# Pair pass of a graph network: weighted edges as the stationary operand, the 64 weight columns moving

## The chip, the cores and the metric

One core of a Trainium2 chip. The metric is the time of one execution on the device in microseconds; three runs of the kernel before took 6227.4, 6231.18 and 6233.44 us, median 6231.18. Every profile shows one execution: the times of its instructions on TensorE (PE, with its weight loads as PEld), VectorE (DVE), ScalarE (ACT), GpSimd (POOL) and SyncE (SP), and the clock that was granted to TensorE.

## The reference, cut to what matters

3125 nodes with 64 features, 103125 edges. Four layers, each with a layer norm and a relu ahead and its result added to x. The change touches the last one:

```python
p1 = jnp.tanh(p @ pp_W + pp_b)                          # nodes x 64
pair = jnp.concatenate([p1[idx_i], p1[idx_j]], axis=-1)  # edges x 128
h = pair @ pi_W1 + pi_b1                                 # edges x 64
h = (h @ pi_W2).reshape(-1, H, N_BASIS)                  # edges x 64 x 8
i1 = jnp.einsum('ecb,eb->ec', h, basis)                  # basis: 8 numbers of each edge
i2 = jnp.tanh(i1 @ ii_W + ii_b)                          # edges x 64
return p.at[idx_i].add(i2)
```

The kernel has multiplied the weights of the two linear maps ahead: with h the 64 hidden features of an edge and b its eight basis numbers, i2 = tanh(sum over basis and hidden of b * h * w_z + ii_b), a contraction over 8 x 64 = 512 products.

## The kernel before, in words

The pair pass is `slot_pairs`, the last stage but one. The edges are sorted by target node into 98 windows of 32 nodes; a window has 9 tiles of 128 edge slots, worked in 3 groups of 3 tiles (384 edges). So there are 294 groups, k = 0 to 293, and window w = k // 3. All the tensors that matter lie with features on the partitions and the 384 edges of the group as columns, in fp32 where nothing else is said.

For each group:

- POOL fetches the far end's table rows of each tile by indirect DMA (L3341), four windows ahead.
- PE turns one-hot rows and split basis of the edges (bf16) into columns (`turn_edges`, L3357 and L3358), ACT copies both out (L3449, L3450).
- PE makes the hidden features of the 384 edges in `h_ps` (`features`: L3373, a transpose of the fetched rows, plus L3375, the near node's row by one-hot product); the 64 features stand twice, on partitions 0 to 63 and 64 to 127. ACT copies them out (L3456).
- PE replicates two basis numbers at a time over the two halves of the partitions (`replicate`, L3384, four per group, into three banks in turn). DVE multiplies each with the hidden features into `z[:, k % 2, r, :]` (`weigh`, L3529): the weighted edges, four blocks r (c in the contraction) of 128 partitions x 384 edges.
- `contract` (L3395): for each of the four blocks and each half of a tile's edges, `w_z` (128 rows x 64 columns) is the stationary operand and 192 columns of z move. The result `y_ps` has 64 output features of the first half of each tile on partitions 0 to 63 and those of the second half on partitions 64 to 127, 192 columns.
- ACT takes the Tanh of it into `i2t`, the bias as a column (L3462). PE turns it back so that edges stand on the partitions (`turn_back`, L3408: six products with the identity of 64x64), and ACT copies the result into `i2` (`take_i2`, L3468).
- `aggregate` (L3422) adds `i2` into the window's 32 nodes, the one-hot rows being the stationary operand; DVE copies the sum out once a window (L3533).

DVE also prepares the next window's one-hot tables and the split of its basis numbers into three bf16 parts, one job after each group's products: `make_hot3` (L3491) after the first group, `split_basis` (L3512 to L3520, five steps in turn) after the second, `make_hot` (L3498) after the third. The transposes of a window's first group need the first two of them.

Each engine works its queue strictly in the order written. PE's order in iteration k is: features(k), turn_back(k - 2), turn_edges(k + 1), replications 0 to 2 of group k, contract(k - 1), aggregate(k - 2), replication 3 of group k. ACT's is: hidden features of k, take_i2(k - 2), the copies of turn_edges(k + 1), Tanh of k - 1.

Two earlier places of the kernel are needed for comparison, both with fp32 operands. `node_tables` (L582 and L585) multiplies 125 nodes as stationary operand with tables of weights as moving one, and adds a bias by a product of a row of ones with the bias row; for the pair pass (`slot_uv`) a tile is two products L582 of 64 columns and one bias product. L1990 and L1992 make two columns of every 125 nodes in the same way. L1899 builds dense matrices, 128 weight columns and 250 moving ones.

Of the kernel before, what the change touches and what calls it, by code (L numbers as in the profile page):

```python
# [34 lines left out]
ACT = mybir.ActivationFunctionType  # L35
AX_X = mybir.AxisListType.X

P = 128
N = 3125
E = 103125  # L40
D = 64
# [31 lines left out]
GROUPS = 3  # L73
GG = GTILES // GROUPS
# [3164 lines left out]
def slot_pairs(core, got):  # L3239
# [18 lines left out]
    with Stage(nc, "slot") as st:  # L3258
# [8 lines left out]
        bas = st.sb("bas", [P, 2, GC], BF16)  # L3267
        hid = st.sb("hid", [P, 2, GC])
        z = st.sb("z", [P, 2, 4, GC])
        i2t = st.sb("i2t", [P, 2, GG * D])  # L3270
        i2 = st.sb("i2", [P, 2, GG, D])
        third = st.sb("third", [P, SIDE])
        half = st.sb("half", [P, P])
# [2 lines left out]
        y = st.sb("y", [GW, GWINS, D])  # L3276
        rep = [st.bank(f"rep{r}")[:, 0:GC] for r in range(3)]
        h_ps = st.bank("h")[:, 0:GC]
        tr = st.bank("tr", BF16)
        y_ps = st.bank("y")[:, 0:GG * D]  # L3280
        turn_ps = st.bank("turn")[:, 0:GG * D].rearrange("p (i c) -> p i c", i=GG)
        out_ps = st.bank("out")[0:GW, 0:D]
        rec_in = [st.sem(f"rec_in{i}") for i in range(RECS)]
        near_in = [st.sem(f"near_in{i}") for i in range(RINGS)]
        rows_got, base = core.rows_got, list(core.rows_sofar)
        for w in range(GWINS):
            core.rows_sofar[w % AHEAD] += 16 * GTILES
        (step, hot3_set, split_set, hot_set, tr_done, tr_taken, h_done, hid_set, rep_done, z_set, y_done, i2t_set, turned,
         i2_set, summed, out_done, stored, loaded) = (
            st.sem(n) for n in ("step", "hot3_set", "split_set", "hot_set", "tr_done", "tr_taken", "h_done", "hid_set",  # L3290
                                "rep_done", "z_set", "y_done", "i2t_set", "turned", "i2_set", "summed", "out_done", "stored",
                                "loaded"))

        def blocks(i):
# [3 lines left out]
        with nc.Block() as block:  # L3298
# [46 lines left out]
            @block.tensor  # L3345
            def _(pe):
                def turn_edges(k):

                    w, g = k // GROUPS, k % GROUPS
                    if g == 0:  # L3350
                        pe.wait_ge(hot3_set, w + 1)
                        pe.wait_ge(split_set, w + 1)
                    if k >= 1:
                        pe.wait_ge(tr_taken, k)
                    for i in range(GG):
                        t, cols = g * GG + i, slice(i * P, (i + 1) * P)
                        pe.transpose(tr[0:SIDE, cols], hot3[:, w % 2, t, :], core.identb[:, :])  # L3357
                        mm = pe.transpose(tr[:, 512 + i * P:512 + (i + 1) * P],  # L3358
                                          split[:, w % 2, t, :, :].rearrange("p r s -> p (r s)"), core.identb[:, :])
                    mm.then_inc(tr_done, 1)  # L3360

                def features(k):

                    w, g = k // GROUPS, k % GROUPS
                    if g == 0:
                        pe.wait_ge(rows_got[w % AHEAD], base[w % AHEAD] + (w // AHEAD + 1) * 16 * GTILES)
                        pe.wait_ge(near_in[w % RINGS], (w // RINGS + 1) * 16)
                    pe.wait_ge(tr_taken, k + 1)
                    if k >= 1:
                        pe.wait_ge(hid_set, k)  # L3370
                    for i in range(GG):
                        cols = slice(i * P, (i + 1) * P)
                        pe.matmul(h_ps[:, cols], far[:, w % AHEAD, g * GG + i, :], core.ident[:, :], start=True, stop=False,  # L3373
                                  is_transpose=True)
                        mm = pe.matmul(h_ps[:, cols], near[:, w % RINGS, :], spread[:, k % 2, cols], start=False, stop=True)  # L3375
                    mm.then_inc(h_done, 1)

                def replicate(k, rs):

                    for r in rs:  # L3380
                        n = 4 * k + r
                        if n >= 3:
                            pe.wait_ge(z_set, n - 2)
                        pe.matmul(rep[n % 3], pick[r * GW:(r + 1) * GW, :], bas[r * GW:(r + 1) * GW, k % 2, :], start=True,  # L3384
                                  stop=True).then_inc(rep_done, 1)

                def contract(k):

                    pe.wait_ge(z_set, 4 * (k + 1))
                    if k >= 1:  # L3390
                        pe.wait_ge(i2t_set, k)
                    for c in range(4):
                        of = z[:, k % 2, c, :].rearrange("p (i a e) -> p a i e", i=GG, a=2)
                        for a_ in range(2):
                            mm = pe.matmul(y_ps[a_ * D:(a_ + 1) * D, :], core.w_z[:, c, :], of[:, a_], start=(c == 0),  # L3395
                                           stop=(c == 3))
                    mm.then_inc(y_done, 1)

                def turn_back(k):

                    w, g = k // GROUPS, k % GROUPS
                    pe.wait_ge(i2t_set, k + 1)
                    if k >= 1:
                        pe.wait_ge(i2_set, k)
                    for i in range(GG):
                        for a_ in range(2):
                            rows = slice(a_ * D, (a_ + 1) * D)
                            mm = pe.matmul(turn_ps[rows, i, :], i2t[rows, k % 2, i * D:(i + 1) * D], core.ident[rows, rows],  # L3408
                                           start=True, stop=True)
                    mm.then_inc(turned, 1)  # L3410

                def aggregate(k):

                    w, g = k // GROUPS, k % GROUPS
                    pe.wait_ge(i2_set, k + 1)
                    if g == 0:
                        pe.wait_ge(hot_set, w + 1)
                        if w >= 1:
                            pe.wait_ge(out_done, w)
                    for i in range(GG):  # L3420
                        t = g * GG + i
                        mm = pe.matmul(out_ps, hot[:, w % 2, t, :], i2[:, k % 2, i, :], start=(t == 0), stop=(t == GTILES - 1))  # L3422
                    mm.then_inc(summed, 1)

                pe.wait_ge(step, 10)
                turn_edges(0)
                for k in range(KS + 2):
                    if k < KS:
                        features(k)
                    if k >= 2:  # L3430
                        turn_back(k - 2)
                    if k + 1 < KS:
                        turn_edges(k + 1)
                    if k < KS:
                        replicate(k, range(3))
                    if 1 <= k <= KS:
                        contract(k - 1)
                    if k >= 2:
                        aggregate(k - 2)
                    if k < KS:  # L3440
                        replicate(k, range(3, 4))

            @block.scalar
            def _(act):
                def take_edges(k):
                    act.wait_ge(tr_done, k + 1)
                    if k >= 2:
                        act.wait_ge(rep_done, 4 * (k - 1))
                    act.copy(spread[:, k % 2, :], tr[0:SIDE, 0:GC])  # L3449
                    act.copy(bas[:, k % 2, :], tr[:, 512:512 + GC]).then_inc(tr_taken, 1)  # L3450

                def take_hid(k):
                    act.wait_ge(h_done, k + 1)
                    if k >= 2:
                        act.wait_ge(z_set, 4 * (k - 1))
                    act.copy(hid[:, k % 2, :], h_ps).then_inc(hid_set, 1)  # L3456

                def tanh(k):
                    act.wait_ge(y_done, k + 1)
                    if k >= 2:  # L3460
                        act.wait_ge(turned, k - 1)
                    act.activation(i2t[:, k % 2, :], y_ps, ACT.Tanh, bias=core.b_ii_col[:, 0:1]).then_inc(i2t_set, 1)  # L3462

                def take_i2(k):
                    act.wait_ge(turned, k + 1)
                    if k >= 2:
                        act.wait_ge(summed, k - 1)
                    act.copy(i2[:, k % 2, :, :], turn_ps).then_inc(i2_set, 1)  # L3468

                take_edges(0)  # L3470
                for k in range(KS + 2):
                    if k < KS:
                        take_hid(k)
                    if k >= 2:
                        take_i2(k - 2)
                    if k + 1 < KS:
                        take_edges(k + 1)
                    if 1 <= k <= KS:
                        tanh(k - 1)
# [167 lines left out]
```

## Time and profile before

| | |
|---|---|
| median of 3 runs | 6231.18 us |
| the profiled execution | 6241.26 us, its span 6239.4 us |
| mean granted clock of PE | 0.824 |
| PE | 4633.2 us, 74% of the span |
| PE's weight loads | 3107.3 us, 50% |
| POOL | 4092.2 us, 66% |
| DVE | 3080.1 us, 49% |
| ACT | 1797.2 us, 29% |
| L3395, the contraction: matmuls | x4704, 448.5 us busy, 333 ns each |
| L3408, the turn back: matmuls | x3528, 166.0 us busy, 226 ns each |

The span runs from the first to the last instruction. An engine's busy time is the union of its instructions. Matmuls overlap: one takes 0.2 to 0.4 us from start to end, but the next one starts long before that end, so the pace of a row of matmuls is read from start to start. In the timeline a run of equal instructions stands in one row, with its count behind an x. The clock is a share of 2.4 GHz; it has two levels, 1.00 and 0.50 (1.2 GHz), and a value between is a mean over a stretch in which it changed.

### The profile page before, as it was taken

How to read it: one execution, taken by the hardware profiler on the slowest of the kernel's cores; microseconds unless marked ns; L12 is line 12 of the kernel's file. 1: busy time of each engine (PE TensorE's matmuls, PEld its weight loads, DVE VectorE, ACT ScalarE, POOL GpSimd, SP SyncE). 2: the span in 40 equal slices, each digit the busy share in tenths (PEclk: the TensorE clock that was granted, in tenths of full speed). 3: DMA queues.
4: the chain of work that ended last, by engine and by line, in shares of the span. 5: the costliest groups of instructions: out<-in, count | busy, mean ns of one | idle time of the engine just before them, and what ended most of it. 6: DMA issues, size and time to landing. Idle time of an engine off the chain costs nothing. (4 is left out here: it accounts for less than half of the span.)

```text
span 6239.4 us, 107329 instructions
## 1 busy us (share of the span) xinstructions
PE 4633.2 (74%) x41206; PEld 3107.3 (50%) x41206; DVE 3080.1 (49%) x6008; ACT 1797.2 (29%) x4764; POOL 4092.2 (66%) x3669
## 2 busy tenths in 40 slices
PE   1777499983888888747777775787830299999997
PEld 1666388862555555512222222665720266666665
DVE  3444399962666666412222223784110266666665
ACT  0000144442444444411111111121010144444443
POOL 0224299977777777667777774687067777777773
PEclk9999799977999999955555555787955699999999
DMA  3000144334555555332222222234920122212211
GB/s 82 11 2 3 35 147 146 141 105 117 138 136 138 138 138 138 84 57 52 59 57 57 58 55 48 103 116 173 376 31 4 25 58 54 56 53 55 54 53 40
DMA packets 327063, 529.55 MB, mean 85 GB/s; under 512 B 195966, under 2 KB 226748, under 8 KB 310406
## 3 DMA queue, kind: packets, MB, share of 16 engines
q0 software_dynamic: 128512, 213.37, 15.3%
q1 hardware_dynamic: 196663, 308.81, 15.3%
q8 instruction: 327, 5.36, 0.4%
q14 instruction: 175, 1.43, 0.1%
q10 hardware_dynamic: 1386, 0.58, 0.0%
HBM read 411.46 MB, written 110.39 MB: 84 GB/s over the span
## 5 line engine op out<-in xcount | busy, mean ns | idle before, releaser
L216 POOL DMA_INDIRECT edge_rows<-edge_rec,slot x825 | 1014.3, 1229 | 729.2 <-issue 362.9
L3341 POOL DMA_INDIRECT slot_far<-far_rows,slot_rec x882 | 890.6, 1010 | 353.7 <-issue 246.7
L2655 POOL DMA_INDIRECT one_src_rows<-one_rows,win_src x882 | 860.1, 975 | 296.9 <-issue 268.7
L2355 POOL DMA_INDIRECT head_src_rows<-head_rows,win_src x882 | 840.6, 953 | 276.2 <-issue 256.7
L3529 DVE TENSOR_TENSOR slot_z<-slot_ps_rep,slot_hid 128x384 f32<-128x384 f32 x1176 | 601.2, 553 | 421.6 <-PE slot_ps_rep L3384 421.6
L1899 PE MATMUL dense_ps_made<-dense_cell,dense_row 128*128 128x250 f32 x2500 | 547.8, 377 | 23.7 <-POOL dense_cell L1882 14.5
L1899 PEld LDWEIGHTS dense_ps_made<-dense_cell,dense_row 128*128 128x128 f32 x2500 | 468.0, 190 | 103.3 <-ACT dense_full L1913 35.1
L2375 PE MATMUL head_ps_m<-ident,head_src_rows 128*128 128x128 f32 x1764 | 358.8, 289 | 206.5 <-DMA head_src_rows<-head_rows,win_src 204.9
L2506 DVE TENSOR_TENSOR head_pos<-head_ps_m,head_small 128x384 f32<-128x384 f32 x588 | 300.4, 553 | 362.9 <-ACT head_small L2454 347.4
L3395 PE MATMUL slot_ps_y<-slot_z,w_z 128*64 128x192 f32 x4704 | 448.5, 333 | 0.2 <-DVE slot_z L3529 0.2
L3357 PE MATMUL slot_ps_tr<-identb,slot_hot 128*96 128x128 bf16 x882 | 139.0, 229 | 401.1 <-DVE slot_split L3520 335.2
L2674 PE MATMUL one_ps_m<-ident,one_src_rows 128*128 128x128 f32 x294 | 139.8, 475 | 362.5 <-DMA one_src_rows<-one_rows,win_src 362.5
L2375 PEld LDWEIGHTS head_ps_m<-ident,head_src_rows 128*128 128x128 f32 x1764 | 254.8, 144 | 280.1 <-DMA head_src_rows<-head_rows,win_src 252.1
L2777 DVE TENSOR_TENSOR one_pos<-one_ps_m,one_small 128x384 f32<-128x384 f32 x98 | 54.7, 558 | 641.1 <-ACT one_small L2742 634.5
L2454 ACT ACTIVATE head_small<-head_ps_m 128x384 f32<-128x384 f32 x588 | 254.6, 484 | 387.7 <-PE head_ps_m L2377 387.6
L3395 PEld LDWEIGHTS slot_ps_y<-slot_z,w_z 128*64 128x64 f32 x4704 | 312.5, 137 | 84.6 <-issue 50.9
L2377 PE MATMUL head_ps_m<-head_spread,head_xr 96*128 96x128 bf16 x1764 | 327.5, 224 | 0.0
L3357 PEld LDWEIGHTS slot_ps_tr<-identb,slot_hot 128*96 128x96 bf16 x882 | 98.2, 122 | 425.0 <-DVE slot_rest L3518 335.4
L1882 POOL TENSOR_TENSOR dense_cell<-dense_same,dense_weight 128x1250 f32<-128x1250 f32 x125 | 285.0, 2280 | 21.5 <-DVE dense_same L1858 18.3
L2021 PE MATMUL soft_ps_flat<-soft_share,soft_aug 125*65 125x125 f32 x1250 | 287.7, 406 | 0.9 <-POOL soft_share L1983 0.9
L3142 DVE TENSOR_TENSOR slots_hot<-iota_row,slots_own 125x294 bf16<-125x294 f32 x275 | 127.9, 466 | 300.6 <-PE slots_ps_run L3125 300.6
L3449 ACT COPY slot_spread<-slot_ps_tr 96x384 bf16<-96x384 bf16 x294 | 139.7, 475 | 445.0 <-PE slot_ps_tr L3358 403.0
(353 smaller groups left out, 9887.8 us busy)
## 6 DMA issues: line engine op xcount, KB each, us to landing
gcn_share<-dense_ew SPq DMA_DIRECT2D x50, 1562.5 KB, 14.6
dense_ew<-dense_full SPq DMA_DIRECT2D x25, 1562.5 KB, 5.3
dense_rel<-dense_full SPq DMA_DIRECT2D x25, 1562.5 KB, 9.4
soft_share<-dense_rel SPq DMA_DIRECT2D x25, 1562.5 KB, 6.7
head_rel_b<-win_rel SPq DMA_DIRECT2D x98, 288.0 KB
one_rel_b<-win_rel SPq DMA_DIRECT2D x98, 288.0 KB, 3.5
head_src_rows<-head_rows,win_src POOLq DMA_INDIRECT x882
one_src_rows<-one_rows,win_src POOLq DMA_INDIRECT x882
```

The lines of the kernel that those rows point to most:

```text
L216: pool.indirect_dma_start(self.edge_rows, bass.IndirectOffsetOnAxis(ap=self.slot[:, t:t + 1], axis=0), self.edge_rec[:, t, :], None, bound ...
L1882: pool.tensor_tensor(cell[n % SLOTS][:, :, :, 1, :], same[:, n % 2, :, :, :], weight[:, c % 2, :, g * WN:(g + 1) * WN].unsqueeze(3).to_bro ...
L1899: mm = pe.matmul(made[w], row[r][:, half, w, :], cell[r][:, half, w, :, :], start=(half == 0), stop=(half == 1))
L2021: mm = pe.matmul(flat_ps[c % 2], aug[:, t, :], share[0:ET, c % RINGS, :, t], start=(t == 0), stop=(t == NT - 1))
L2355: pool.indirect_dma_start(src_rows[:, s, t, :], None, rows, bass.IndirectOffsetOnAxis(ap=core.win_src[:, w, t:t + 1], axis=0)).then_inc(ro ...
L2375: pe.matmul(to, src_rows[:, r, t, 1 + c * (P + 1):(c + 1) * (P + 1)], core.ident[:, :], start=True, stop=False, is_transpose=True)
L2377: mm = pe.matmul(to, xr[:, s, c * P:(c + 1) * P], spread[0:96, s, t * P:(t + 1) * P], start=False, stop=True)
L2506: last = v.tensor_tensor(pos[:, k % 2, c, :], m_ps[k % 2][c], small[:, k % 2, c, :], ALU.max)
L2655: pool.indirect_dma_start(src_rows[:, s, t, :], None, core.one_rows[t % GROUPS % 2], bass.IndirectOffsetOnAxis(ap=core.win_src[:, w, t:t + ...
L3341: pool.indirect_dma_start(far[:, s, t, :], None, core.far_rows, bass.IndirectOffsetOnAxis(ap=rec[:, w % RECS, t, 0:1], axis=0)).then_inc(r ...
L3395: mm = pe.matmul(y_ps[a_ * D:(a_ + 1) * D, :], core.w_z[:, c, :], of[:, a_], start=(c == 0), stop=(c == 3))
L3529: v.tensor_tensor(z[:, k % 2, r, :], rep[(4 * k + r) % 3], hid[:, k % 2, :], ALU.mult).then_inc(z_set, 1)
```

## The change

The roles in `contract` are exchanged. For each of the three tiles of a group and each block c, the 128 weighted edges of the tile are the stationary operand (128 rows x 128 columns) and `w_z[:, c, :]` moves with its 64 columns. The result has edges on the partitions, as `i2` needs it: `y_ps` becomes two banks of 128 x 3 x 64, used in turn. The bias is added by a product of a row of ones (1 row x 128 columns) with the bias row (64 columns), first of each tile. The Tanh writes `i2` directly. `turn_back`, `take_i2`, `i2t` and their two semaphores are gone.

```diff
                 def contract(k):
                     pe.wait_ge(z_set, 4 * (k + 1))
-                    if k >= 1:
-                        pe.wait_ge(i2t_set, k)
-                    for c in range(4):
-                        of = z[:, k % 2, c, :].rearrange("p (i a e) -> p a i e", i=GG, a=2)
-                        for a_ in range(2):
-                            mm = pe.matmul(y_ps[a_ * D:(a_ + 1) * D, :], core.w_z[:, c, :], of[:, a_], start=(c == 0),
-                                           stop=(c == 3))
+                    if k >= 2:
+                        pe.wait_ge(i2_set, k - 1)
+                    for i in range(GG):
+                        pe.matmul(y_ps[k % 2][:, i, :], core.ones[0:1, :], core.b_ii[0:1, :], start=True, stop=False,
+                                  skip_group_check=True)
+                        for c in range(4):
+                            mm = pe.matmul(y_ps[k % 2][:, i, :], z[:, k % 2, c, i * P:(i + 1) * P], core.w_z[:, c, :],
+                                           start=False, stop=(c == 3), skip_group_check=True)
                     mm.then_inc(y_done, 1)
-                def turn_back(k):
-                    pe.wait_ge(i2t_set, k + 1)
-                    if k >= 1:
-                        pe.wait_ge(i2_set, k)
-                    for i in range(GG):
-                        for a_ in range(2):
-                            rows = slice(a_ * D, (a_ + 1) * D)
-                            mm = pe.matmul(turn_ps[rows, i, :], i2t[rows, k % 2, i * D:(i + 1) * D], core.ident[rows, rows],
-                                           start=True, stop=True)
-                    mm.then_inc(turned, 1)
...
                 for k in range(KS + 2):
                     if k < KS:
                         features(k)
-                    if k >= 2:
-                        turn_back(k - 2)
...
                 def tanh(k):
                     act.wait_ge(y_done, k + 1)
                     if k >= 2:
-                        act.wait_ge(turned, k - 1)
-                    act.activation(i2t[:, k % 2, :], y_ps, ACT.Tanh, bias=core.b_ii_col[:, 0:1]).then_inc(i2t_set, 1)
-                def take_i2(k):
-                    act.wait_ge(turned, k + 1)
-                    if k >= 2:
                         act.wait_ge(summed, k - 1)
-                    act.copy(i2[:, k % 2, :, :], turn_ps).then_inc(i2_set, 1)
+                    act.activation(i2[:, k % 2, :, :], y_ps[k % 2], ACT.Tanh).then_inc(i2_set, 1)
...
                     if k < KS:
                         take_hid(k)
-                    if k >= 2:
-                        take_i2(k - 2)
```

## Rows read from the trace of the kernel before

**Rows 1.** Busy us (instructions) of each engine, PEclk, DMA share, GB/s: the whole pass.
```profile
4944.20:6214.00 1269.80, 1201.33 (x14694) 848.18 (x14694) 839.77 (x1953) 608.37 (x1468) 880.32 (x872) 1.00 0.20 53
```

**Rows 2.** Timeline, PE in the pass: start us, us from start to end, instruction, [idle before].
```profile
5406.78 0.23 PE L3357 MATMUL slot_ps_tr<-identb,slot_hot 128*96 128x128 bf16 x1 [0.68 <-issue]
...
5409.39 0.33 PE L3384 MATMUL slot_ps_rep<-slot_bas,slot_pick 32*128 32x384 bf16 x1
5409.66 0.33 PE L3373 MATMUL slot_ps_h<-ident,slot_far 128*128 128x128 f32 x1
...
5410.32 0.56 PE L3408 MATMUL slot_ps_turn<-ident,slot_i2t 64*64 64x64 f32 x12
5410.81 0.26 PE L3357 MATMUL slot_ps_tr<-identb,slot_hot 128*96 128x128 bf16 x1
...
5411.55 1.52 PE L3395 MATMUL slot_ps_y<-slot_z,w_z 128*64 128x192 f32 x16
5413.00 0.52 PE L3422 MATMUL slot_ps_out<-slot_i,slot_hot 128*32 128x64 f32 x6
5413.46 0.33 PE L3384 MATMUL slot_ps_rep<-slot_bas,slot_pick 32*128 32x384 bf16 x1
```

**Rows 3.** Timeline, DVE at the same place.
```profile
5404.98 0.56 DVE L3529 TENSOR_TENSOR slot_z<-slot_ps_rep,slot_hid 128x384 f32<-128x384 f32 x1 [0.59 <-PE slot_ps_rep L3384]
...
5406.48 0.20 DVE L3520 CAST slot_split<-slot_rest 128x72 bf16<-128x72 f32 x1
...
5409.76 0.56 DVE L3529 TENSOR_TENSOR slot_z<-slot_ps_rep,slot_hid 128x384 f32<-128x384 f32 x1 [0.59 <-PE slot_ps_rep L3384]
```

**Rows 4.** Groups of instructions by line: count, busy us, mean ns, idle before.
```profile
L3395 PEld LDWEIGHTS slot_ps_y<-slot_z,w_z 128*64 128x64 f32 x4704 | 312.5, 137 | 84.6 <-issue 50.9 <-DVE slot_z L3529 0.3
```

**Rows 5.** Timeline, PE in the tables of an earlier stage, full clock.
```profile
2637.92 1.21 PE L582 MATMUL tab_win_ps_res<-w_gat,heads_t 128*125 128x130 f32 x8 [0.20 <-DVE tab_win_rest L608]
```

**Rows 6.** Timeline, PE with two moving columns, full clock.
```profile
3893.59 0.37 PE L1992 MATMUL soft_ps_first<-b_rel,ones 1*125 1x2 f32 x2
3893.89 0.38 PE L1990 MATMUL soft_ps_first<-w_rel,h_t 64*125 64x2 f32 x2
```

**Rows 7.** Timeline, PE in the tables of the pair pass, half clock.
```profile
4580.69 1.10 PE L582 MATMUL slot_uv_ps_res<-w_pair,slot_p 64*125 64x64 f32 x4
4581.72 0.68 PE L585 MATMUL slot_uv_ps_res<-b_pair,ones 1*125 1x64 f32 x2
4582.33 1.10 PE L582 MATMUL slot_uv_ps_res<-w_pair,slot_p 64*125 64x64 f32 x4
```

**Rows 8.** Busy time of each engine and PEclk (columns as in rows 1), five stretches.
```profile
2626.00:2628.00 2.00, 1.79 (x13) 1.41 (x12) 0.83 (x5) 1.36 (x9) 1.70 (x2) 0.99 0.11 4
...
3893.00:3897.00 4.00, 3.69 (x22) 3.56 (x22) 0.00 (x0) 1.28 (x1) 1.58 (x2) 0.85 0.67 207
3897.00:3901.00 4.00, 4.00 (x18) 3.87 (x17) 0.00 (x0) 0.00 (x0) 0.00 (x0) 0.50 1.01 431
...
4559.40:4599.00 39.60, 39.60 (x147) 33.98 (x146) 8.77 (x47) 13.90 (x95) 31.67 (x27) 0.50 0.36 46
...
4950.00:4954.00 4.00, 4.00 (x25) 2.49 (x23) 2.21 (x6) 0.90 (x3) 3.09 (x4) 0.51 0.19 49
```

**Rows 9.** Timeline, PE in the first groups of the pass, half clock.
```profile
4947.73 0.47 PE L3373 MATMUL slot_ps_h<-ident,slot_far 128*128 128x128 f32 x1
...
4948.74 0.31 PE L3357 MATMUL slot_ps_tr<-identb,slot_hot 128*96 128x128 bf16 x1
...
4949.95 2.83 PE L3395 MATMUL slot_ps_y<-slot_z,w_z 128*64 128x192 f32 x16
4952.71 0.50 PE L3384 MATMUL slot_ps_rep<-slot_bas,slot_pick 32*128 32x384 bf16 x1
4953.14 0.47 PE L3373 MATMUL slot_ps_h<-ident,slot_far 128*128 128x128 f32 x1
```

**Rows 10.** Timeline, PE in the dense build, full clock.
```profile
1099.64 4.59 PE L1899 MATMUL dense_ps_made<-dense_cell,dense_row 128*128 128x250 f32 x21
```

More of the change, by code:

```diff
@@ L3269, in slot_pairs @@
         z = st.sb("z", [P, 2, 4, GC])
-        i2t = st.sb("i2t", [P, 2, GG * D])
         i2 = st.sb("i2", [P, 2, GG, D])
@@ L3279, in slot_pairs @@
         tr = st.bank("tr", BF16)
-        y_ps = st.bank("y")[:, 0:GG * D]
-        turn_ps = st.bank("turn")[:, 0:GG * D].rearrange("p (i c) -> p i c", i=GG)
+        y_ps = [st.bank(f"y{i}")[:, 0:GG * D].rearrange("p (i c) -> p i c", i=GG) for i in range(2)]
         out_ps = st.bank("out")[0:GW, 0:D]
@@ L3287, in slot_pairs @@
             core.rows_sofar[w % AHEAD] += 16 * GTILES
-        (step, hot3_set, split_set, hot_set, tr_done, tr_taken, h_done, hid_set, rep_done, z_set, y_done, i2t_set, turned,
+        (step, hot3_set, split_set, hot_set, tr_done, tr_taken, h_done, hid_set, rep_done, z_set, y_done,
          i2_set, summed, out_done, stored, loaded) = (
             st.sem(n) for n in ("step", "hot3_set", "split_set", "hot_set", "tr_done", "tr_taken", "h_done", "hid_set",
-                                "rep_done", "z_set", "y_done", "i2t_set", "turned", "i2_set", "summed", "out_done", "stored",
+                                "rep_done", "z_set", "y_done", "i2_set", "summed", "out_done", "stored",
                                 "loaded"))
@@ L3389, in contract @@
                     pe.wait_ge(z_set, 4 * (k + 1))
-                    if k >= 1:
-                        pe.wait_ge(i2t_set, k)
-                    for c in range(4):
-                        of = z[:, k % 2, c, :].rearrange("p (i a e) -> p a i e", i=GG, a=2)
-                        for a_ in range(2):
-                            mm = pe.matmul(y_ps[a_ * D:(a_ + 1) * D, :], core.w_z[:, c, :], of[:, a_], start=(c == 0),
-                                           stop=(c == 3))
-                    mm.then_inc(y_done, 1)
-                def turn_back(k):
-                    w, g = k // GROUPS, k % GROUPS
-                    pe.wait_ge(i2t_set, k + 1)
-                    if k >= 1:
-                        pe.wait_ge(i2_set, k)
-                    for i in range(GG):
-                        for a_ in range(2):
-                            rows = slice(a_ * D, (a_ + 1) * D)
-                            mm = pe.matmul(turn_ps[rows, i, :], i2t[rows, k % 2, i * D:(i + 1) * D], core.ident[rows, rows],
-                                           start=True, stop=True)
-                    mm.then_inc(turned, 1)
+                    if k >= 2:
[6 more added lines that the diff above has]
+                                           start=False, stop=(c == 3), skip_group_check=True)
+                    mm.then_inc(y_done, 1)
                 def aggregate(k):
```

## The prediction

> **What bounds the kernel now.** I read the page's list of engines and its 40 slices first: PE is the busiest engine, and the last quarter of the span is the pair pass. Then the busy time of that pass, from the first features to the last aggregation [rows 1]: of 1269.8 us PE works 1201.3, POOL 880.3, DVE 839.8, ACT 608.4, at a granted clock of 1.00 (2.4 GHz). PE sets the pace. These are 294 groups (98 windows of three), 4.32 us each.
>
> Then PE in order of time [rows 2], start to start: features (L3373, L3375) 0.66, turn back (L3408, twelve instructions) 0.49, edge transposes and three replications 0.74, contraction (L3395, sixteen) 1.45, aggregation 0.46, fourth replication 0.27: 4.07 us. One group in three takes 4.78 by DVE's products (5404.98 to 5409.76 [rows 3]): before its transposes PE stood 0.68. DVE makes the last product of the group before and then the five steps of the basis split, the last of which ends at 5406.68; the transposes start at 5406.78. As a product starts 0.37 after its replication (5409.39 and 5409.76), the way from the fourth replication to those transposes is 2.17 us, whatever PE has to do meanwhile. (2 x 4.07 + 4.78)/3 = 4.31 agrees with 4.32.
>
> **The change, part by part.** *Removed on PE:* turn back 0.49 and the old contraction 1.45, 1.94 us a group, all on the path. *Removed on ACT:* a copy; ACT is idle half the time [rows 1], so it is worth nothing. Aggregation still waits for a Tanh of the iteration before, long done. With y in two banks the contraction's wait goes to a Tanh one iteration further back; nothing is queued behind it that would wait.
>
> *Added on PE:* for each of three tiles one bias product (one row) and four products with 128 weight columns and 64 moving ones. An fp32 product is two instructions here, each with its load (4704 loads of L3395 for 294 x 8 products [rows 4]): 3 x 5 x 2 = 30 pairs of load and matmul, instead of 16 + 12. The new ones load 128 columns and move 64; the old ones loaded 64 and moved 192.
>
> The load sets their pace. L582 with 125 weight columns and 130 moving, at full clock, is eight in 1.21 us, at most 0.28 of it the last one's tail [rows 5]: 0.133 each. With two moving columns [rows 6] a pair starts every 0.30, 0.150 each, a change of the row count (64 to 1) with every pair included. One stage has almost the new shape: 125 weight columns, 64 moving, fp32, and a one-row bias product in turn with it [rows 7]. There a tile of four L582 and two L585 takes 1.64 us (4580.69 to 4582.33), and four L582 alone 1.03; with a tail of 0.41 taken off 1.10 one is 0.23, and the two changes of row count cost the remaining 0.26. This is at half clock (0.50, 1.2 GHz).
> At full clock 30 x 0.133 = 3.99 and 30 x 0.150 = 4.50 are the ends; I take 4.42, 0.133 each and half of the 0.26 for each tile, rounded up by 0.01 a tile. At half clock a tile of ten is 1.64 + 4 x 0.23 = 2.56, three are 7.68, and 128 columns in place of 125 add 2% of it: 7.82. The ends are 6.9 (30 x 0.23) and 8.1 (another 0.1 a tile for the changes between 128 rows and 1).
>
> The Trainium skill, "TensorE: Matmul & The Clock Gate", section "LDWEIGHTS (loading the stationary operand)", puts a load at columns/1.2 ns, 107 ns for 128 columns. The rows give more, 133 at full clock, and decide; by the page the time at full clock would be about 6650, still slower than before.
>
> *The clock* is the larger term. The table stage of rows 7 keeps PE busy in all 39.6 of 39.6 us and has clock 0.50 throughout [rows 8]. In the stage of rows 6 it was 0.85 over 3893 to 3897 and 0.50 over the next 4 us: PE was busy in all of these 4 us and did nothing but load 125 columns for each two that moved. Against that, L582 with 130 columns moving on 128 rows rose to 0.99 in 2626 to 2628 [rows 8]. And the pair pass itself begins at half clock (0.51 over 4950 to 4954 [rows 8]) and left it behind 2.76 us of the old contraction [rows 9], whose columns move almost without a break. So before it rose PE moved columns on many rows; stretches in which it mostly loads weights, or works on few rows, stand at half clock though PE looks busy. L1899, 21 of 250 columns in 4.59 us [rows 10], gives 0.84 to 0.87 ns a column, so 64 columns move for 54 ns of each 133: the array moves in 40% of the new contraction, which is two thirds of the group. The pass starts at half clock, and the row nearest in shape (rows 7) stayed there. That one has 64 rows and one, the new one 128 and one: here I choose, and am least sure.
>
> *Sum at half clock.* From the pass's own first groups [rows 9]: features 4947.73 to 4948.74, 1.01; transposes and three replications to 4949.95, 1.21; fourth replication 0.43. Aggregation has no row there: these grew by 1.5 to 1.6 and the old contraction by 1.9, so 0.46 becomes 0.70 to 0.87, taken 0.80. With 7.82 that is 11.27. On DVE's side the 2.17 grow by 0.17 (a replication takes 0.50 instead of 0.33); PE arrives after 0.43 + 1.01 = 1.44 and waits 0.90 once a window, 0.30 a group. (11.27 + 0.30) x 294 = 3402, against 1269: +2133. The profiled execution took 6241.3, its span 6239.4; 6241 + 2133 = 8374, and as the median of the runs is 10 us below that execution: **8360 us**. POOL's 880 us lie in 3402 and bound nothing; what follows the pass is the same.
>
> **The rivals.**
> (a) *Full clock holds.* In this kernel: 128-row weights keep the clock where L582 (rows 8) and the old pass kept it. A group is 4.07 - 1.94 + 4.42 = 6.55, and DVE's chain shows more, as turn back no longer fills it: 2.17 - 0.27 - 0.66 = 1.24 a window, 0.41 a group. 6.96 x 294 = 2046, +777: about 7010; with 3.99 or 4.50 it is 6880 to 7030. Against it: the stages of rows 6 and 7 had no gaps either and stood at 0.50. The Trainium skill is for it: on the same page, section "HAM oscillation — how this bites in real kernels", idle gaps between bursts are what takes the clock down, and this stream has hardly any.
> (b) *The clock swings:* transposes, features and aggregation raise it, the next contraction drops it. For it: that remainder is two to three us in a row of dense work. Between the two others, 7100 to 8100.
> (c) *Faster: the loads hide.* Were loads of 128 columns hidden fully behind the moves, one instruction would cost 54 to 56 ns; 30 of them 1.68, against the 1.94 removed. A group is then 3.81 + 0.41, 0.1 x 294 = 30 us are won: 6200. It decides from a pace below 65 ns on; nothing with 125 weight columns comes oftener than every 133.
>
> **How the numbers follow.** Half clock 0.60 (own range 8090 to 8450, with 6.9 and 8.1), full clock 0.25, swinging 0.12, faster 0.02, no difference 0.01. A measurement of this kernel can tell 0.2%, 12 us, from nothing; the first three lie far above. The range has to span them: 6960 to 8430.
>
> **What would show it.** The granted clock of the pass: 0.50 for the forecast, 1.00 for (a), between for (b). The new products, 8820 matmuls: a mean near 0.41 us, loads near 0.33 at half clock (rows 7 have 0.41 as tail); near 0.24 and 0.19 at full. From the contraction's start to the aggregation: 7.8 or 4.4 us. The wait of the transposes, once a window: 0.9 or 1.2. PE busy in over 90% of the pass in all cases. The forecast is wrong in its main term if the clock is 1.00, and in its mechanism if 30 pairs take less than 3.9 us.

## The result and the profile after

The changed kernel takes 8192.12 us (median of 4 runs, 8191.72 to 8193.92) against 6232.31 of the kernel before beside it (4 runs): the ratio is 1.3144, with a 95% interval of 1.3121 to 1.3167. Forecast were 8360 us, in 6960 to 8430.

Two lines of the page after, PE's busy tenths and its granted clock in 40 slices of the longer span (8190.5 us):

```profile
PE   3775997688887577776787308999999999999998
PEclk9999997899999555555789555555555555555555
```

The pair pass begins in the 25th slice: from there to the end PE is busy 8 or 9 tenths and the clock stands at 5 tenths. The busy time of each engine over the pass, in the columns of [rows 1], which it answers (the pass begins 6 us sooner here, at 4938.4, and the row leaves those out):

```profile
4944.20:8166.00 3221.80, 3152.45 (x15251) 2658.72 (x15250) 836.35 (x1948) 485.03 (x1170) 823.59 (x868) 0.50 0.08 21
```

3221.8 us instead of 1269.8, at 0.50 instead of 1.00: all of the difference lies here. PE is busy in 98% of it, POOL in a quarter. The timeline of PE for one group, in the columns of [rows 2]. After the change features are L3371 and L3373, transposes L3355, replications L3382, the bias product L3391, the four products L3394, aggregation L3408:

```profile
5600.38 0.31 PE L3355 MATMUL slot_ps_tr<-identb,slot_hot 128*96 128x128 bf16 x1
...
5601.16 0.50 PE L3382 MATMUL slot_ps_rep<-slot_bas,slot_pick 32*128 32x384 bf16 x3
5601.45 0.52 PE L3391 MATMUL slot_ps_y<-b_ii,ones 1*128 1x64 f32 x2
5601.90 1.97 PE L3394 MATMUL slot_ps_y<-w_z,slot_z 128*128 128x64 f32 x8
5603.80 0.69 PE L3391 MATMUL slot_ps_y<-b_ii,ones 1*128 1x64 f32 x2
5604.42 1.97 PE L3394 MATMUL slot_ps_y<-w_z,slot_z 128*128 128x64 f32 x8
5606.32 0.69 PE L3391 MATMUL slot_ps_y<-b_ii,ones 1*128 1x64 f32 x2
5606.93 1.97 PE L3394 MATMUL slot_ps_y<-w_z,slot_z 128*128 128x64 f32 x8
5608.83 0.85 PE L3408 MATMUL slot_ps_out<-slot_i,slot_hot 128*32 128x64 f32 x6
5609.61 0.50 PE L3382 MATMUL slot_ps_rep<-slot_bas,slot_pick 32*128 32x384 bf16 x1
5610.04 0.47 PE L3371 MATMUL slot_ps_h<-ident,slot_far 128*128 128x128 f32 x1
...
5611.95 0.31 PE L3355 MATMUL slot_ps_tr<-identb,slot_hot 128*96 128x128 bf16 x1 [0.69 <-issue]
```

The contraction runs from 5601.45 to 5608.83, 7.38 us, where turn back and the old one took 0.49 and 1.45 [rows 2]. A tile is 2.52 us (5603.80 to 5606.32): 0.62 until its first L3394 and 1.90 for eight of them; the first tile of a group takes 2.35 (5601.45 to 5603.80). Once a window the transposes still wait. The groups of the new products by line, the columns of [rows 4]:

```profile
L3394 PE MATMUL slot_ps_y<-w_z,slot_z 128*128 128x64 f32 x7056 | 1736.2, 428 | 0.0
L3394 PEld LDWEIGHTS slot_ps_y<-w_z,slot_z 128*128 128x128 f32 x7056 | 1570.4, 327 | 103.7
L3391 PE MATMUL slot_ps_y<-b_ii,ones 1*128 1x64 f32 x1764 | 556.7, 417 | 0.7 <-DVE slot_z L3505 0.7
```

7056 + 1764 = 8820 matmuls, the loads 0.327 us each and the matmuls 0.42, the durations of half clock.

### The profile page after: what moved, and what is told of

The parts are those of the page before. It is cut to its first block and busy times, and to the rows that moved or that the text cites. A ratio compares the mean times of both kernels' runs of the same rounds, so it can differ in the third digit from the quotient of the medians.

```text
span 8190.5 us, 107625 instructions
## 1 busy us (share of the span) xinstructions
PE 6582.5 (80%) x41794; PEld 4914.8 (60%) x41794; DVE 3078.3 (38%) x6008; ACT 1674.5 (20%) x4470; POOL 4032.5 (49%) x3669
## 3 DMA queue, kind: packets, MB, share of 16 engines
q14 instruction: 170, 1.39, 0.1%
## 5 line engine op out<-in xcount | busy, mean ns | idle before, releaser
L3339 POOL DMA_INDIRECT slot_far<-far_rows,slot_rec x882 | 838.4, 951 | 2269.4 <-DMA slot_rec<-edge_rows 2029.2
L3394 PE MATMUL slot_ps_y<-w_z,slot_z 128*128 128x64 f32 x7056 | 1736.2, 428 | 0.0
L3394 PEld LDWEIGHTS slot_ps_y<-w_z,slot_z 128*128 128x128 f32 x7056 | 1570.4, 327 | 103.7
L3391 PE MATMUL slot_ps_y<-b_ii,ones 1*128 1x64 f32 x1764 | 556.7, 417 | 0.7 <-DVE slot_z L3505 0.7
L3355 PE MATMUL slot_ps_tr<-identb,slot_hot 128*96 128x128 bf16 x882 | 217.5, 313 | 401.4 <-DVE slot_split L3496 334.5
L3391 PEld LDWEIGHTS slot_ps_y<-b_ii,ones 1*128 1x128 f32 x1764 | 474.8, 309 | 70.3 <-DVE slot_z L3505 1.1
L3446 ACT ACTIVATE slot_i<-slot_ps_y 128x192 f32<-128x192 f32 x294 | 97.0, 330 | 2008.1 <-PE slot_ps_y L3394 2008.1
L3355 PEld LDWEIGHTS slot_ps_tr<-identb,slot_hot 128*96 128x96 bf16 x882 | 172.3, 197 | 447.1 <-DVE slot_rest L3494 334.7
L3371 PE MATMUL slot_ps_h<-ident,slot_far 128*128 128x128 f32 x882 | 327.6, 439 | 8.7 <-DMA slot_far<-far_rows,slot_rec 8.7
L2674 PEld LDWEIGHTS one_ps_m<-ident,one_src_rows 128*128 128x128 f32 x294 | 53.9, 183 | 414.2 <-DMA one_src_rows<-one_rows,win_src 391.1
```

Source lines behind the costliest of these rows:

```text
L3339: pool.indirect_dma_start(far[:, s, t, :], None, core.far_rows, bass.IndirectOffsetOnAxis(ap=rec[:, w % RECS, t, 0:1], axis=0)).then_inc(r ...
L3391: pe.matmul(y_ps[k % 2][:, i, :], core.ones[0:1, :], core.b_ii[0:1, :], start=True, stop=False, skip_group_check=True)
L3394: mm = pe.matmul(y_ps[k % 2][:, i, :], z[:, k % 2, c, i * P:(i + 1) * P], core.w_z[:, c, :], start=False, stop=(c == 3), skip_group_check= ...
```

## The experiments

Where the number of runs is not given, a time is from a single run and has no interval. What is read from such runs is the clock, paces in the timeline, and differences of more than a hundred microseconds.

### What sets the clock: columns moved

The first kernel moves 128 columns where the changed one moves 64, behind the same loads. `w2` is `w_z` with 64 more columns behind each block's, `b2` the same for the bias; only the first 64 columns of the result are used.

```diff
-                        pe.matmul(y_ps[k % 2][:, i, :], core.ones[0:1, :], core.b_ii[0:1, :], start=True, stop=False,
+                        n = WIDE_N if True else D        # WIDE_N = 128
+                        pe.matmul(y_ps[k % 2][:, i, 0:n], core.ones[0:1, :], b2[:, 0:n], start=True, stop=False,
...
-                            mm = pe.matmul(y_ps[k % 2][:, i, :], z[:, k % 2, c, i * P:(i + 1) * P], core.w_z[:, c, :],
+                            mm = pe.matmul(y_ps[k % 2][:, i, 0:n], z[:, k % 2, c, i * P:(i + 1) * P], w2[:, c, 0:n],
```

> The products move 128 columns instead of 64 (the block's 64 weight columns and 64 columns once more); the loads, their number and their order are those of the changed kernel, the extra columns are not used. Theory C (columns moving on many rows keep the clock up, time spent in loads does not): the clock is 1.00 in the pass, a pair costs the 0.133 us of its load, the contraction 4.0 to 4.5 us instead of 7.4, a group 6.6 to 7.0 us instead of 10.96, and the kernel takes 6900 to 7050 us: twice the columns, and over 1100 us faster. Rival L (a series of 128-column fp32 loads keeps the clock at half, whatever moves): the clock stays 0.50, 128 columns in two passes are about 0.213 us and hide in the load's 0.22, 8190 us and up to 50 more.

It took 7056.16 us (4 runs; ratio to before 1.1312, interval 1.1293 to 1.1331): twice the columns, and 1136 us less than the changed kernel. That is 6 us above the range given, and the clock was not quite 1.00. One contraction in the timeline, then two stretches in the columns of [rows 1]:

```profile
5603.14 0.38 PE L3396 MATMUL slot_ps_y<-slot_b,ones 1*128 1x128 f32 x2
5603.45 1.16 PE L3399 MATMUL slot_ps_y<-slot_w,slot_z 128*128 128x128 f32 x8
...
5607.55 0.52 PE L3413 MATMUL slot_ps_out<-slot_i,slot_hot 128*32 128x64 f32 x6
...
4968.00:7000.00 2032.00, 1919.30 (x14955) 1558.24 (x14954) 815.65 (x1919) 460.72 (x1151) 808.75 (x851) 0.95 0.13 33
...
5064.20:5074.00 9.80, 9.80 (x43) 7.99 (x44) 2.29 (x5) 0.70 (x2) 7.44 (x8) 0.50 0.18 47
```

The contraction takes 4.41 us (5603.14 to 5607.55). The clock came up at 4968 and is 0.95 on average from there on, because it falls 21 times in the pass, for 10 us each (5064 to 5074 is the first). Rival L, the loads themselves, is out: they are all still there.

The falls do not come just anywhere. PE around the first of them:

```profile
5063.17 0.23 PE L3359 MATMUL slot_ps_tr<-identb,slot_hot 128*96 128x128 bf16 x1 [1.18 <-issue]
...
5064.13 2.08 PE L3399 MATMUL slot_ps_y<-slot_w,slot_z 128*128 128x128 f32 x8
```

Each of the 21 came 0.7 to 1.0 us after PE had stood 1.17 to 1.18 us in the once-a-window wait for VectorE. Most of these waits were not followed by a fall, so the wait alone does not decide it. The kernels further below that have no such wait did not lose full clock once they had it, until the pass ended.

The second kernel uses `n = WIDE_N if k < KS // 2 else D`, so it changes back to 64 columns in the middle.

> As the run with 128 moving columns in the first 147 groups, then 64 columns as in the changed kernel. Theory C: clock 1.00 in the first half and 0.50 from a few us behind the switch on; near the mean of both, 7550 to 7650 us. Rival S (the clock only stays where the pass found it: at half because it began at half): 1.00 to the end, 6950 to 7050 us. Rival L: 0.50 throughout, 8190 us.

7618 us. The first group with 64 columns starts its contraction at 5984.95. The clock around that:

```profile
5984.90:5988.70 3.80, 3.80 (x31) 3.46 (x29) 1.90 (x4) 0.87 (x3) 0.00 (x0) 1.00 0.08 22
5988.80:7560.00 1571.20, 1538.30 (x7449) 1297.05 (x7449) 409.37 (x956) 237.75 (x573) 383.83 (x405) 0.50 0.08 20
```

It fell at 5988.7, inside that first contraction, though PE was busy in all 3.8 us and had no gap, and did not come back in 1571 us; the last wait before it had ended at 5971.74, 17 us earlier. So the changed kernel is not slow only because it began at half clock (rival S): from full clock it falls to half within 4 us of the first 64-column contraction's start. In those 3.8 us at full clock, a tile of ten took 1.39 us:

```profile
5984.95 0.33 PE L3396 MATMUL slot_ps_y<-slot_b,ones 1*128 1x64 f32 x2
5985.20 1.10 PE L3399 MATMUL slot_ps_y<-slot_w,slot_z 128*128 128x64 f32 x8
5986.24 0.43 PE L3396 MATMUL slot_ps_y<-slot_b,ones 1*128 1x64 f32 x2
...
5987.63 0.43 PE L3396 MATMUL slot_ps_y<-slot_b,ones 1*128 1x64 f32 x2
```

### Rows count as well

The run with 128 columns again, with half the rows: `z[0:D, ...]` and `w2[0:D, c, 0:n]` in the four products.

> As the run with 128 moving columns (7056 us, mostly at full clock), but the four products of a tile use only the first 64 of 128 rows, so half of each sum is left out; loads of 128 columns, moves of 128 columns, counts and order stay. Theory R (columns count for the clock by how many rows they move on): the clock stays 0.50 and the time is near the changed kernel's, 8100 to 8250 us. Rival K (only columns count): 0.91 in the pass as in that run, 7056 us.

8380 us, and the pass at half clock:

```profile
5000.00:8000.00 3000.00, 2941.16 (x13465) 2339.65 (x13464) 740.34 (x1725) 430.17 (x1036) 735.94 (x781) 0.50 0.08 20
```

The same number of loads and moved columns as in the 7056 us kernel (whose clock in the pass was 0.95, not the 0.91 named above); only the rows are halved, in the loads and in the moves alike. The rows weigh in, and rival K is out. Which of the two halvings did it, this run does not separate; that it is the moves, as theory R has it, is argued from the runs in which the loads stayed and the moves changed. This also answers why the stage of [rows 7], 64 rows and 64 columns, could be no full proof for 128 rows. The time lies 130 us above the range given, as a tile takes 2.72 us, 0.2 more than with 64 columns on 128 rows. A tile of 128 columns on 128 rows takes the same 2.7 us in the half-clock stretches of the 7056 us kernel: at half clock the longer moves show.

### Rising and holding

A filler was put ahead of each tile of the changed kernel: `for _ in range(2): pe.matmul(h_ps, core.identb[:, :], bas[:, (k + 1) % 2, :], start=True, stop=True)`, after a wait on `hid_set` that is long fulfilled.

> The changed kernel with its 64 moving columns, and ahead of each tile's products two bf16 products with 128 rows and 384 moving columns into a bank that is free then; their results are overwritten. Theory C: the clock rises to 1.00; the six fillers cost 6 x 0.16 = 0.96 us a group, the 30 pairs stand at 0.133 and their changes of rows, 4.0 to 4.5 together; a group is 7.6 to 8.0 us and the kernel 7200 to 7330 us, so added work makes it some 900 us faster. Rival L: the clock stays 0.50, the fillers cost 6 x 0.32 = 1.92 us a group, 565 us in all, 8755 us.

8877 us, 0.50 in the pass: the fillers bought nothing, and cost 685 us, 120 more than the rival's 565. The group's contraction with its fillers takes 9.57 us instead of 7.38, and begins 0.14 later behind the replications; 2.33 times 294 is 685:

```profile
5608.36 0.50 PE L3382 MATMUL slot_ps_rep<-slot_bas,slot_pick 32*128 32x384 bf16 x3
5608.79 0.82 PE L3395 MATMUL slot_ps_h<-slot_bas,identb 128*128 128x384 bf16 x2
...
5618.36 0.85 PE L3413 MATMUL slot_ps_out<-slot_i,slot_hot 128*32 128x64 f32 x6
```

Theory C as stated there fell. I had asked of a pass at half clock what I had worked out for one at full clock. Three more kernels asked whether rising and holding differ, all with VectorE's jobs in an early order (next part), so that no wait disturbs the pass. The first two differ in nothing but the first 20 groups: 96 columns throughout, and `n = WIDE_N if k < 20 else 96`. The third uses 128 columns in the first 20 groups and then exactly what had failed, 64 columns with two fillers.

> The changed kernel with 96 moving columns and VectorE's jobs in the early order. Theory H (getting from half to full clock takes denser work than holding full clock): the pass begins at half clock and stays there, 7.38 us for the contraction as with 64 columns, the once-a-window wait of 0.87 us gone: 8190 - 85 = about 8105 us. Rival M (the clock follows the present mix alone, and 96 columns are enough as 128 were): 1.00 and 6850 to 6950 us.

> As the run with 96 columns throughout, but the first 20 groups move 128 and so bring the clock up. From group 20 on the two kernels run the same instructions. Theory H: the clock is 1.00 to the end, the contraction 4.4 us, a group 6.5 us, 6850 to 6950 us, 1200 us less than its twin. Rival M: the same time and the same clock as its twin within 30 us.

> The first 20 groups move 128 columns; from then on 64 columns with the two bf16 fillers of 384 columns ahead of each tile, which did not raise the clock from half in the earlier run (8877 us); VectorE's jobs in the early order. Theory H: what could not raise the clock can hold it, 1.00 to the end; the 30 pairs with 64 moving columns take 4.0 to 4.5 us at full clock, the fillers 0.96, a group 7.4 to 7.6 us, 7100 to 7200 us. Rival M: the clock falls back behind group 20 and it takes 8650 to 8850 us.

The pass of the 96-column kernel (first two rows), of its twin (next two), and the middle of the one with fillers:

```profile
4944.20:5499.70 555.50, 555.50 (x2629) 458.92 (x2628) 144.55 (x336) 83.77 (x202) 163.34 (x172) 0.50 0.09 23
5499.90:6984.00 1484.10, 1483.45 (x12567) 1249.61 (x12567) 678.10 (x1603) 376.98 (x965) 699.92 (x693) 1.00 0.14 37
```

```profile
4944.20:4988.70 44.50, 44.50 (x205) 35.76 (x204) 11.79 (x30) 6.66 (x16) 30.08 (x32) 0.50 0.19 50
4988.80:6770.00 1781.20, 1780.06 (x15059) 1496.98 (x15057) 810.91 (x1919) 451.62 (x1155) 847.22 (x837) 1.00 0.14 37
```

```profile
5800.00:6900.00 1100.00, 1092.41 (x8670) 817.94 (x8670) 417.68 (x995) 233.13 (x597) 451.58 (x449) 1.00 0.12 31
```

The filler kernel took 7136 us: the fillers and products that stood at half clock for 3900 us hold full clock to the end here. The two kernels differ by 1741 us, and in two things, the first 20 groups and the early order. The run that had failed still waited 0.69 us once a window, and no run has its stream in the early order from the start. So this pair agrees with theory H, but it does not exclude that the waits kept the clock down.

The 96-column pair differs in the first 20 groups alone. The 96-column kernel took 7021 us, 1084 less than expected: it stood at half clock for 565 us with an unchanged mix and no wait, and then rose by itself and held full clock. Its twin took 6798, 52 below its range; the 224 us between them (1200 were expected) lie in the stretches at half clock (565 and 49 us from the first features on, of which the rows show 555.5 and 44.5). So one mix was found at either level, each for hundreds of microseconds, and which one went with what had run before: the core of H. But I had placed 96 columns on the wrong side, and each kernel was seen in one execution. What let the first one rise just then, no run shows. That the moment varies by itself is seen in the two runs that begin with 128 columns and the old order: with the same instructions the clock came up at 4968.5, 27 us after the start of the pass, in one and at 4954.5, 15 us after it, in the other, where these two stretches stand:

```profile
4952.00:4954.00 2.00, 2.00 (x11) 1.32 (x10) 0.60 (x2) 0.33 (x1) 1.70 (x2) 0.50 0.25 66
...
4956.00:4958.00 2.00, 2.00 (x15) 1.64 (x15) 1.49 (x3) 0.60 (x2) 1.63 (x2) 1.00 0.39 95
```

### The wait on VectorE

In the kernel before, turn back and its copy were left out; the aggregation sums the unturned result.

```diff
-                    if k >= 2:
-                        turn_back(k - 2)
...
-                    act.activation(i2t[:, k % 2, :], y_ps, ACT.Tanh, bias=core.b_ii_col[:, 0:1]).then_inc(i2t_set, 1)
+                    act.activation(i2[:, k % 2, :, :].rearrange("p i c -> p (i c)"), y_ps, ACT.Tanh,
+                                   bias=core.b_ii_col[:, 0:1]).then_inc(i2_set, 1)
```

> The kernel before with the turn back and its copy on ScalarE left out; the Tanh writes its result, unturned, where the copy did, so the aggregation sums other numbers. Theory W (VectorE's basis split sets one group in three, so that taking work from PE there only lengthens the wait): 0.49 us are won in two of three groups, nothing in the third, 196 x 0.49 = 96 us: about 6135 us, the wait of the transposes once a window 1.2 instead of 0.7 us. Rival (all of it counts): 294 x 0.49 = 144, 6088 us.

6176.22 us (4 runs, ratio 0.9898, interval 0.9882 to 0.9915): 61 us won, less than either case. Rows of it from PE's and DVE's timeline and of the whole pass:

```profile
5603.10 0.23 PE L3357 MATMUL slot_ps_tr<-identb,slot_hot 128*96 128x128 bf16 x1 [1.41 <-issue]
...
5602.05 0.43 DVE L3513 CAST slot_split<-slot_rest 128x72 bf16<-128x72 f32 x1
...
4944.20:6160.00 1215.80, 1076.37 (x11148) 750.02 (x11146) 848.42 (x1950) 494.25 (x1171) 852.91 (x869) 0.95 0.21 55
```

The wait grew from 0.68 to 1.41, more than the turn back's 0.49, and ate all that was won in that group, as theory W says. Two things came on top. A cast of the split took 0.43 us instead of 0.20 (0.39 on average) and made DVE's chain longer, some 19 us over 98 windows; why is open. And the clock was 0.95 in the pass instead of 1.00: it fell 31 times for 3.4 us, each time 0.2 to 1.3 us after a wait of 1.2 to 1.4 us. In the kernel before, with a wait of 0.68, it never fell within the pass. By the 1.5 to 1.6 of the prediction's comparison of levels, an estimate, the 106 us at half clock cost 35 to 40 us. The two are enough for the 41 us by which the time lies above theory W's figure.

The other way to test W is to take the wait away. VectorE's three jobs each move one group ahead:

```diff
+                make_hot3(1)
...
-                    if w + 1 < GWINS:
-                        (make_hot3, split_basis, make_hot)[g](w + 1)
+                    if g == 0 and w + 1 < GWINS:
+                        split_basis(w + 1)
+                    if g == 1 and w + 1 < GWINS:
+                        make_hot(w + 1)
+                    if g == 2 and w + 2 < GWINS:
+                        make_hot3(w + 2)
```

> The kernel before with VectorE's three jobs for the next window each moved one group ahead (basis split behind the first group's products, one-hot rows behind the second's, the table for the transposes behind the third's of the window before): same instructions, other order. Theory W (the basis split held the transposes up once a window): the wait of 0.68 us goes in each of 98 windows, 67 to 75 us, 6155 to 6170 us. Rival (the wait only moves to the next thing, POOL's gathers, which need about 11.3 us of the 12.9 us window, or VectorE's next product): under 20 us are won, 6215 us or more.

6163.25 us against 6236.44 (4 and 7 runs; ratio 0.9882, interval 0.9865 to 0.9898): 73 us less, as W has it. PE is busy in 1191.48 of 1195.8 us of the pass now:

```profile
4944.20:6140.00 1195.80, 1191.48 (x14666) 844.14 (x14663) 838.09 (x1944) 606.40 (x1464) 842.74 (x868) 1.00 0.22 56
```

This kernel beats both: the old roles of the operands, with the wait gone. The same order in the changed kernel:

> The changed kernel with VectorE's jobs in the early order. Theory W: its wait of the transposes, 0.87 us once a window, goes: 98 x 0.87 = 85 us, 8105 us. Rival: at half clock something else is late then, under 20 us. The clock stays 0.50 in both.

8110.18 us (2 runs), 82 less than the changed kernel and 5 above the figure.

```profile
5000.00:8000.00 3000.00, 3000.00 (x14616) 2553.25 (x14617) 805.79 (x1878) 467.15 (x1125) 792.61 (x830) 0.50 0.08 22
```

PE is busy in 3000 of 3000 us, and the clock is 0.50.

### What the bias product costs

First over 125 rows (`core.ones[0:ET, :]`, `core.b_ii[:, :]`), so that the rows hardly change; then left out (`start=(c == 0)` on the first product).

> The changed kernel with the bias product over 125 rows of ones and bias instead of one (the bias is then added 125 times). Theory T (a change between one row and 128 makes a load wait for the move before it): a tile's ten products take 2.25 us at half clock instead of 2.52, 0.27 x 3 x 294 = 240 us less, about 7950 us. Rival: the 2.52 us are loads alone, 8190 us.

> The changed kernel without the bias product (the bias is left out). A tile is then eight products of 0.22 to 0.24 us at half clock instead of ten and two changes of rows in 2.52: 1.8 to 1.9. Theory T: 0.65 x 3 x 294 = 570 us less, about 7620 us at clock 0.50. Rival (what the bias product costs is hidden in its neighbours' loads, 2 of 10 loads only): 0.46 x 3 x 294 = 400 us, 7790 us.

8005 and 7627 us. The second tile of a group in the first (2.14 us, 6001.93 to 6004.07) and the contraction of the second:

```profile
6001.93 0.63 PE L3391 MATMUL slot_ps_y<-b_ii,ones 125*128 125x64 f32 x2
6002.36 1.91 PE L3394 MATMUL slot_ps_y<-w_z,slot_z 128*128 128x64 f32 x8
6004.07 0.64 PE L3391 MATMUL slot_ps_y<-b_ii,ones 125*128 125x64 f32 x2
```

```profile
6002.31 0.50 PE L3382 MATMUL slot_ps_rep<-slot_bas,slot_pick 32*128 32x384 bf16 x3
6002.74 5.38 PE L3392 MATMUL slot_ps_y<-w_z,slot_z 128*128 128x64 f32 x24
6008.05 0.85 PE L3406 MATMUL slot_ps_out<-slot_i,slot_hot 128*32 128x64 f32 x6
```

Theory T holds: with equal rows ten products take 2.14, with two changes of rows 2.52, so the changes cost 0.38 a tile at half clock. The contraction without a bias takes 5.31 us, 2.07 less; 565 us of the changed kernel are the bias product, which the old layout had for nothing as ScalarE's bias column. The first run saved 187 of the 240 us expected although the tile was shorter than expected. The timeline says why. The one-row bias product starts 0.29 us behind the start of the three replications (5601.16 and 5601.45), a product on 125 or 128 rows 0.43 (6002.31 and 6002.74 here; 5999.31 and 5999.75 in the first run). So the first tile of a group gains next to nothing. The first run's whole contraction is 0.79 shorter (6.59 against 7.38) and begins 0.14 later, which leaves 0.65 times 294, 191 us; the second's leaves 2.07 less 0.14, times 294, 567 us.

## Why the prediction was right, and where its steps missed

- *PE bounds, and nothing else will.* Right: PE is busy 98% of the new pass, POOL 823.6 of 3221.8 us.
- *30 pairs, paced by their loads.* Right in kind. At full clock a tile with 64 columns takes 1.39, three are 4.17, 0.25 below the 4.42 of rival (a), whose own terms add to 4.41; that the contraction with 128 columns comes to 4.41 is a coincidence, as it is another shape. At half clock it was 7.38, where I took 7.82. The 0.44 have three parts: 0.14 that I had added for 128 columns in place of 125, 0.12 because a tile is 2.52 and not 2.56, and 0.17 because the first tile of a group, behind the replications of 32 rows, takes only 2.35.
- *The other parts at half clock.* Features 1.02 (forecast 1.01), fourth replication 0.43 (0.43), aggregation 0.78 (0.80, scaled from full clock). Transposes and replications take 1.07 where the first groups' row had given 1.21. The row was good for the old kernel, where a contraction on 128 rows follows; the new one begins with the one-row bias product, which starts 0.14 sooner behind the replications. With the bias product on 125 rows it is 1.22 again, and without it 1.21.
- *The wait on DVE,* 0.90 a window: the features start at 5610.04 and take 1.02 us, the transposes start at 5611.95, which leaves 0.89; and 82 us went when the wait was taken away.
- *The sum.* 1.02 + 1.07 + 7.38 + 0.78 + 0.43 + 0.30 = 10.98 a group, times 294 = 3228; measured from the first features (4938.4) to the last aggregation (8164.2) it is 3226. The forecast of 11.57 was 0.59 above: 0.44 from the contraction and 0.14 from the start of the bias product. For the pass that is 3402 against 3226, 176 us too high, and the stages ahead of it ended 6 us sooner than before. That the forecast as a whole is only 168 too high is chance: it took off 10 us because the old kernel's profiled execution was slower than its median, which the changed kernel's was not, and rounded 4 away.
- *The clock,* the term of most doubt, went to half as the likeliest case said. Of the 1960 us, at least 1136 go with the clock (8192 less 7056, and that run still had 0.95 and moved twice the columns); the exchange of operands itself costs at most the rest, 824, at full clock, where rival (a) had 777. That rival's condition, 128-row weights keeping the clock, fails with 64 columns; it holds with 96 in two kernels without the wait, and with 128 but for the 21 short falls. The choice between the two was a guess by the nearest row, as the prediction says: that row had 64 rows, and the run with 64 rows shows that they matter by themselves.
- *The rule for rival (a).* The changed kernel's early-order twin is busy without a gap for 3000 us at 0.50, and in the second experiment the clock fell within a stretch of 3.8 us without a gap. The Trainium skill, "TensorE: Matmul & The Clock Gate", section "HAM oscillation — how this bites in real kernels", names idle gaps as what throttles. The trace agrees in part: with 128 columns each of the 21 falls came within 1.0 us after a wait of 1.2 us. But for the changed kernel the measurement differs and decides: 64 columns behind each load of 128 throttled without a gap.
- *Rival (b), the swinging clock,* did not occur in the changed kernel, but did in the run with 128 columns (0.95) and in the old kernel without its turn back (0.95), both times behind waits and not by the turn of dense work and contraction that the rival named. *Rival (c)* fell: no pair of 128-column loads came oftener than every 0.12 us.
- One argument of mine was too simple, though the result came out as it said: I spoke of what raises the clock and what keeps it as one thing, and the 96-column pair shows that they differ. I also took the waits as too short to matter for the clock, and the falls behind them in two other kernels speak against that.

## What to carry to other kernels

The operand that is held should be the one that is used for many columns: a pair with a 128-column fp32 load costs 0.12 to 0.13 us at full clock, more than twice the 54 ns that 64 columns move by the prediction's estimate. The 30 of them cost 4.17 us at full clock where the old contraction and the transpose saved had taken 1.94 together. Read the granted clock beside PE's busy share: a stage can be 100% busy at half clock because of its mix, and then even useless columns behind the same loads make it faster (1136 us here). And before work is taken off the busiest engine, look for a place where it waits for another once a period: here moving DVE's jobs one group ahead won 73 us, and removing PE work only 61. Such a wait can also cost the clock: the falls in two of these kernels all came right behind one.

## What the runs showed of the hardware that I had not expected

- The present mix alone does not fix the clock. With 96 columns and no waits a pass stood at 0.50 for 565 us of one unchanged mix, then rose and held 1.00 for 1484; its twin, with 128 columns in the first 20 groups, was at 1.00 after 49 us. A stream of 64 columns and fillers stayed at 0.50 for 3900 us in one kernel and at 1.00 in another that differed in its first 20 groups and in the order of DVE's jobs.
- Waits of about a microsecond can take the clock down in a stream that holds it otherwise: 21 falls of 10 us behind waits of 1.2 us with 128 columns, 31 falls of 3.4 us behind waits of 1.2 to 1.4 us in the old kernel without its turn back, none in the kernel before behind waits of 0.68 us. A kernel with 128 columns and the early order throughout was not run.
- Rows weigh too: with 128 columns the clock is 0.95 on 128 rows and 0.50 on 64, loads and moves halved together.
- Pairs with a load of 128 fp32 columns and 64 moving ones follow each other every (5.38 - 0.43)/23 = 0.215 us at half clock and (1.10 - 0.28)/7 = 0.117 at full; with 128 moving it is (1.16 - 0.28)/7 = 0.126 at full. The pace scales with the granted clock, though not fully by two. The Trainium skill, "TensorE: Matmul & The Clock Gate", section "LDWEIGHTS (loading the stationary operand)", puts a load at columns/1.2 ns, 107 ns for 128 columns. The pace at half clock is twice that, and the paces at full clock are 10 to 20% above it.
- Between products with 128-column loads, the two changes of row count of a tile (128 to 1 and back) cost 0.38 us at half clock, 0.19 each if they are alike. Behind the replications of 32 rows the one-row product started 0.14 us sooner than one on 125 or 128 rows.
